# Four parts of 32 samples in every block of a recommendation kernel, six gathers a step

## The edit

All blocks are gathered in four parts, so each tile has 32 samples and 16 k. Gathers are spread six a step from step 4 on, instead of 39 in five steps. The sums over k go straight to `h_in`, and the partial sums with their finishing reductions leave. The right operands of layer 1 are made one position earlier, and so are the transposes.

```diff
-PARTS = [4, 4, 2, 1]
+PARTS = [4, 4, 4, 4]
-PE_RIGHT = {0: (13, 1), 1: (14, 1), 2: (0, 0), 3: (0, 0), 4: (2, 0), 5: (5, 0), 6: (8, 0), 7: (11, 0)}
-PE_ROWS = 14
+PE_RIGHT = {0: (13, 1), 1: (14, 1), 2: (0, 0), 3: (0, 0), 4: (1, 0), 5: (4, 0), 6: (7, 0), 7: (10, 0)}
+PE_ROWS = 13
 def gathers_of_step(s):
     todo = [(n, j) for n in range(GATHERED_FIRST, len(PART_LIST)) for j in range(gathers_in(n))]
-    done = [min(len(todo), (0, 2)[x] if x < 2 else 12 + 39 * (x - 2) // 5) for x in (s, s + 1)]
+    done = [min(len(todo), 2 * x if x < 2 else 8 * x - 6 if x < 4 else 6 * x + 2) for x in (s, s + 1)]
     return todo[done[0]:done[1]]
-        sums0 = sb("sums0", [P, TILES // 2, P], F32)
-        sums1 = sb("sums1", [P, TILES // 2, P], F32)
+        pick_f = sb("pick_f", [P, NPICK, P], F32)
-                pe.wait_ge(h_ready, (2 * PARTS_TO_FINISH - 1, 2 * PARTS_TO_FINISH)[c])
+                pe.wait_ge((summed0, summed1)[c], TILES // 2)
             def sum1(pair):
                 n, ns, _, _ = tile_place(2 * pair)
                 dve.wait_ge(z_ready, 2 * pair + 2)
-                to = h_in[:, 1, :] if PARTS[PART_LIST[n][0]] == 4 else None
                 at = part_columns(n)[0]
-                sum_over_k(z[:], ns, sums1[:, pair, 0:ns] if to is None else to[:, at:at + ns]) \
-                    .then_inc(summed1, 1)
+                sum_over_k(z[:], ns, h_in[:, 1, at:at + ns]).then_inc(summed1, 1)
-            def finish(pair, layer):
...
-                nc.vector.tensor_reduce(h_in[half, layer, at:at + ns], sums.rearrange("p t b -> p b t"), AX.X,
-                                        ALU.add).then_inc(h_ready, 1)
```

More of the change, by code:

```diff
@@ L175 @@
 DONE = contraction_counts()
-PARTS_TO_FINISH = sum(1 for m, _ in PART_LIST if PARTS[m] < 4)
 def build(nc, ids, bases, dense, table, w0_plain, w0_split, w1_plain, w1_split, b0, b1, wt1, bt1, wt2, bt2, wt3,
@@ L231, in build @@
         y_out = z[0:1, 0, :]
-        pick_f = sums1[:, 0:NPICK, :]
         flat = prod[:].rearrange("p r e c -> p (r e c)")
@@ L286, in build @@
         summed1 = sem("summed1")
-        h_ready = sem("h_ready")
         top_mm = sem("top_mm")
@@ L324, in _ @@
             sp.dma_start(factors[:], factors_c).then_inc(factors_in, 16)
-            sp.dma_start(pick_f, pick_c).then_inc(pick_in, 16)
+            sp.dma_start(pick_f[:], pick_c).then_inc(pick_in, 16)
             sp.dma_start(w1_s, w1_split).then_inc(w1_in, 16)
@@ L567, in _ @@
             dve.wait_ge(pick_in, 16)
-            nc.vector.tensor_copy(pick[:], pick_f).then_inc(picks, 1)
+            nc.vector.tensor_copy(pick[:], pick_f[:]).then_inc(picks, 1)
             dve.wait_ge(zeroed, 1)
@@ L606, in sum0 @@
                 dve.wait_ge(y_direct, 2 * pair + 2)
-                to = h_in[HID:P, 0, :] if PARTS[PART_LIST[n][0]] == 4 else None
                 at = part_columns(n)[0]
-                sum_over_k(y[HID:P], ns, sums0[HID:P, pair, 0:ns] if to is None else to[:, at:at + ns]) \
-                    .then_inc(summed0, 1)
+                sum_over_k(y[HID:P], ns, h_in[HID:P, 0, at:at + ns]).then_inc(summed0, 1)
             def sum1(pair):
@@ L681, in _ @@
                     sum0(s // 2 - 1)
-                if j == DVE_SUM0 + 1 and s % 2 == 0 and 2 <= s <= TILES:
-                    finish(s // 2 - 1, 0)
                 if j == DVE_SUM1 and s % 2 == 1 and 3 <= s <= TILES:
                     sum1((s - 3) // 2)
-                if j == DVE_SUM1 + 1 and s % 2 == 1 and 3 <= s <= TILES:
-                    finish((s - 3) // 2, 1)
                 for t in (s - 1, s):
@@ L695, in _ @@
             sum1(TILES // 2 - 1)
-            finish(TILES // 2 - 1, 1)
         @block.scalar
```

## The program it belongs to

```python
e = stack([tbl_f[ids[:, f]] for f in range(48)], axis=1)        # 512 x 48 x 32
x0 = xk = transpose(e, (0, 2, 1))                               # b, k, f
for i, (W, b) in enumerate(((W0, b0), (W1, b1))):
    cross = einsum('bkf,bkg->bkfg', x0, xk).reshape(512, 32, -1)
    z = relu(einsum('bkc,cd->bkd', cross, W) + b)               # d = 128
    if i == 0: xk, direct = split(z, 2, axis=2)
    else:      direct = z
    results.append(direct)
z = concatenate(results, axis=2).sum(axis=1)                    # sum over k
h = concatenate([z, dense_ctx], axis=1)
y = relu(relu(h @ W_top1 + b1) @ W_top2 + b2) @ W_top3
```

## The kernel as it stood

| | before |
|---|---|
| median of 3 runs, us | 1004.86 |
| profiled execution, time / span, us | 1002.86 / 1001.1 |
| TensorE matmul busy, us | 927.4 (93%) |
| VectorE busy, us | 869.7 (87%) |
| GpSimd busy, us | 800.4 (80%) |
| ScalarE busy, us | 550.3 (55%) |
| window 240 to 300 us: TensorE busy, granted clock | 57.39, 1.00 |
| window 300 to 360 us: TensorE busy, granted clock | 45.05, 0.89 |
| window 480 to 540 us: TensorE / GpSimd busy | 59.14 / 56.37 |
| window 780 to 840 us: TensorE / GpSimd busy | 60.00 / 40.75 |

### Profiler output for the unedited kernel

How to read it: one execution, slowest core, us unless ns; L and a number is a source line. 1 busy time by engine, 2 the same in 40 slices (tenths; PEclk the granted TensorE clock), 3 DMA queues, 4 the chain that set the end, 5 groups by cost and what they waited for, 6 DMA issues and landing times.

```text
span 1001.1 us, 10559 instructions
## 1 busy us (share of the span) xinstructions
PE 927.4 (93%) x3592; PEld 629.6 (63%) x3592; DVE 869.7 (87%) x786; ACT 550.3 (55%) x586; POOL 800.4 (80%) x455
## 2 busy tenths in 40 slices
PE   0579999999998599999999999999999999999988
PEld 0346766666665466666666766666666766767654
DVE  4359999989989399999999999999999999999981
ACT  1245655556555155556655555665656566565632
POOL 7668999999895699999999999997767667667751
PEclk9989999999999799999999999999999999999999
DMA  4616313343331232235333342233322322223000
GB/s 151 160 23 162 73 47 60 78 90 81 88 72 44 57 82 47 54 77 97 82 82 81 86 66 48 68 81 78 78 77 77 77 67 51 53 66 104 1 1 7
DMA packets 62310, 71.95 MB, mean 72 GB/s; under 512 B 28001, under 2 KB 31329, under 8 KB 62002
## 3 DMA queue, kind: packets, MB, share of 16 engines
q1 hardware_dynamic: 54834, 67.16, 27.8%
q0 software_dynamic: 6144, 3.16, 2.2%
q10 hardware_dynamic: 1280, 0.97, 0.4%
HBM read 65.74 MB, written 3.15 MB: 69 GB/s over the span
## 4 chain that ended last, share of the span: by engine, by line
PE 59%; POOL 25%; DMA 3%; issue 3%; DVE 3%; ACT 3%; SPq 2%; POOLq 0%; ACTq 0%; DVEq 0%
PE acc L478 18%; POOL prod_lo L390 18%; PE acc L500 12%; PE acc L489 11%; PE acc L490 10%; POOL grouped L382 6%; PE right L458 4%; PE right L433 2%; DVE prod L662 2%; ACT prod_hi L722 2%; POOL rows L382 2%; DMA x_dram<-x_full 1%; SPq L307 1%; DMA rows<-grouped 1%; ACT xs L714 1%
## 5 line engine op out<-in xcount | busy, mean ns | idle before, releaser
L390 POOL TENSOR_TENSOR prod_lo<-prod,prod_hi 128x1024 fp32r<-128x1024 f32 x256 | 613.1, 2399 | 123.1 <-ACT prod_hi L722 120.5
L662 DVE TENSOR_TENSOR prod<-right,left 128x1024 f32<-128x1024 f32 x416 | 493.0, 1217 | 70.2 <-PE right L458 57.7
L722 ACT CAST prod_hi<-prod 128x1024 fp32r<-128x1024 f32 x256 | 269.8, 1054 | 238.8 <-DVE prod L662 234.3
L500 PE MATMUL acc<-prod_lo,w_hi 128*128 128x512 f32 x768 | 305.0, 478 | 22.8 <-POOL prod_lo L390 22.7
L489 PE MATMUL acc<-prod_hi,w_hi 128*128 128x512 f32 x768 | 306.0, 398 | 14.2 <-issue 7.3
L478 PE MATMUL acc<-prod,w_full 128*128 128x512 f32 x640 | 303.6, 597 | 3.8 <-DVE prod L662 3.8
L490 PE MATMUL acc<-prod_hi,w_lo 128*128 128x512 f32 x768 | 302.4, 394 | 0.0
L500 PEld LDWEIGHTS acc<-prod_lo,w_hi 128*128 128x128 f32 x768 | 142.3, 189 | 125.4 <-issue 73.2
L478 PEld LDWEIGHTS acc<-prod,w_full 128*128 128x128 f32 x640 | 121.4, 190 | 95.9 <-issue 78.0
L489 PEld LDWEIGHTS acc<-prod_hi,w_hi 128*128 128x128 f32 x768 | 145.0, 189 | 56.4 <-issue 12.5
L382 POOL DMA_INDIRECT grouped<-in_tables,idx x144 | 140.2, 973 | 48.2 <-issue 24.7
(11 more groups left out here) (49 smaller groups left out, 283.7 us busy)
## 6 DMA issues: line engine op xcount, KB each, us to landing
left<-x_dram SPq DMA_DIRECT2D x189, 256.0 KB, 3.7
left<-x_dram SPq DMA_DIRECT2D x95, 80.0 KB
x_dram<-x_full SPq DMA_DIRECT2D x32, 96.0 KB, 1.9
grouped<-in_tables,idx POOLq DMA_INDIRECT x144, 2.5
prod<-in_w_split SPq DMA_DIRECT2D x2, 1024.0 KB, 7.7
rows<-grouped SPq DMA_DIRECT2D x30, 48.0 KB, 3.8
left<-x_dram ACTq DMA_DIRECT2D x3, 256.0 KB, 4.0
rows<-grouped SPq DMA_DIRECT2D x4, 192.0 KB, 6.6
```

The lines of the kernel that those rows point to most:

```text
L390: nc.gpsimd.tensor_tensor(prod_lo[:, n % SPLIT_RING], prod[:, RING_NO[s, j] % RING], prod_hi[:, n % SPLIT_RING].bitcast(F32), ALU.subtract) \
L500: last = nc.tensor.matmul(acc, w_hi[:, 2 * w + e, :], prod_lo[:, n % SPLIT_RING, e, :], start=False, stop=(final(s, j) and e == 1))
L662: nc.vector.tensor_tensor(prod[:, n % RING], r, two, ALU.mult).then_inc(multiplied, 1)
L722: nc.scalar.copy(prod_hi[:, n % SPLIT_RING], src).then_inc(hi_ready, 1)
```

## A guess before measuring

TensorE was taken to set the end, busy 927.4 of 1001.1 us. Stall -16, transposes +7.3 and other waits -2 made about -11 us net, so 993.5 us was predicted, range 989 to 999.

## Measured

The edit saved 2.6% of the run time.

The changed kernel takes 977.57 us (median of 4 runs, 976.71 to 979.71) against 1004.29 us before, a ratio of 0.9737 (95% interval 0.9717 to 0.9757): 26.7 us faster. Forecast were 993.5 us and a range of 989 to 999; the direction was right, and the gain is more than twice the one forecast.

The account below looks back on a forecast made before the run.

Parts of the forecast that it names:

- a gather that waited for its buffer: Step 9: GpSimd's gather of part 8 waits 17.09 us, TensorE 14.1; with six gathers a step this vanishes, about -16 us.
- TensorE was taken to set the end everywhere: Whole kernel: TensorE, busy 927.4 of 1001.1 us, sets the end, so only holes in its work and added work count.
- other waits for low halves: TensorE's waits for GpSimd outside the large hole, 8.6 us: 2 to 4 us come back, steps 22 to 27 may return 1.
- The transposes: Blocks 2 and 3: sixteen small transposes a tile instead of eight or four add 8 x 0.43 + 8 x 0.49 = +7.3 us.
- The finishing sums: VectorE: the last of the removed sums runs beside the first top matmuls, so removing them gains nothing.
- The risk named, rows that come too late: TensorE waits for rows at several of twelve parts, a few us each, then half clock: about 1010 us; slower 0.08.

## Looking back

### Why the prediction had the direction right and the size wrong

**The main cause was named rightly: a gather that waited for its buffer.** GpSimd runs gathers and low halves in one program order. The gather of part 8 waited 17.09 us for the copy of part 6 out of its buffer, the low halves behind it came late, and TensorE stood for 14.14 us. With four half buffers in place of two whole ones, so that a gather waits for the copy of the part four back, and nothing else changed, the kernel went from 1005.05 to 984.54 us: 20.5 of the change's 26.7 us. The forecast was 16 us, from TensorE's 14.1 us wait and 1.9 us at half clock. For the step that this wait hit it was right: from one layer-1 activation to the next, which is how a step is measured here, that step took 45.15 us and its neighbours 28.97, 16.2 us more. The forecast left out the same wait one part earlier, 2.59 us before the gathers of part 7, which made that step 31.39 us, 2.4 us too long. Together they are 18.6 us; the other 1.9 of the 20.5 us lie between the medians and the profiled executions, and no trace places them.

**The step that failed: TensorE was taken to set the end everywhere, and the gain outside the stall was taken from its recorded waits.** The prediction counted 8.6 us of other waits for low halves (22.7 - 14.1) and expected 2 to 4 us of these back, less 1. All of them went, and more was lost than they show. With the stall gone, the earlier positions of right operands and transposes alone gave 13.3 us (984.54 to 971.22), where TensorE's list of waits for low halves shows 6.4 us. In the changed kernel the steps with gathers, outside the stall and block 3, became about 9.8 us shorter, net of more transposes in block 2. TensorE's records show such a wait short or not at all, because a matmul's record lasts 0.40 us while the next starts 0.23 us later:

```profile
161.03 0.39 PE L490 MATMUL acc<-prod_hi,w_lo 128*128 128x512 f32 x1
161.81 0.73 PE L500 MATMUL acc<-prod_lo,w_hi 128*128 128x512 f32 x2 [0.40 <-POOL prod_lo L390]
```

This matmul of the kernel before starts 0.78 us after the one before it and not 0.23, so 0.55 us late, and 0.40 us is recorded. So from 180 to 240 us TensorE was shown busy 59.16 of 60 us, 1.4% short, while its step could be 2.8% shorter (28.97 to 28.17 us). The Trainium skill, in "Perfetto Trace Analysis", section "Identifying the Most-Contended Engine", says that the matmul busy share does not tell well how close a kernel is to its limit, because pipelined instructions look smaller in the trace. It names the busy share of weight loads as one of two measures to use instead. The trace agrees that the matmul share misleads, though here it made TensorE look busier than it was; weight loads rose from 40.60 to 42.22 us in that window, 4.0%. A second sign on the page before was the chain that ended last: 25% of it lay on GpSimd, against 2% after.

**What made the steps long was two things together, and either alone nearly removes it.** The two are eight gathers a step, which leave GpSimd no slack, and transposes that come late for it. In a step of eight gathers of the kernel before, GpSimd was busy for 26.8 us and idle for 0.16 us before each gather, 28.1 us in all, and once a step it waited some 0.76 us more for a high half: nearly the whole 28.97 us. The traces follow that wait back to the transposes: ScalarE wrote this high half behind two copies of x, which waited for the transposes of a tile. In block 2, with eight transposes a tile, the wait was some 0.3 us and the step 28.55 us. With transposes and right operands one position earlier the wait was gone, and steps of eight gathers took 28.17 us with the old parts, and 28.31 us in the changed kernel with two spare gathers a step added (982.59 us in all). With six gathers at the old positions GpSimd had slack, and steps took 28.26 us (983.32 us in all); with both remedies, in the changed kernel, they take 28.18 us. The prediction named both remedies, fewer gathers and earlier positions, but put them at some 2 us net. VectorE's wait for right operands also fell with the positions alone, from 42.4 to 21.5 us. The rows point to the transposes, but no run moved these without the right operands.

**The transposes: the sum came out nearly right by luck, one price was too low, and the place was half wrong.** The prediction added 0.43 us a tile in block 2 and 0.49 in block 3, from busy times, 7.3 us in all. In the chain the price of block 2 holds (0.43 us), but in block 3 sixteen transposes and the matmul behind them take 1.45 us against 0.67 us for four: 0.78 us, in part because that matmul's successor starts 0.43 us later and not 0.23. Against the kernel before, the changed kernel lost 5.1 us in block 3 and nothing in block 2, since there GpSimd had held the steps at about 28.55 us. Against the kernel with four half buffers and the new positions, but the old parts and gather rate (971.22 us), it takes 6.3 us more in block 3's steps and 1.2 us more in block 2's, where GpSimd kept half of that kernel's steps long: 7.5 us, near the forecast because one price was too low and the other applied to half of the steps. The changed kernel is 6.4 us slower than that one. In the changed kernel no gather waits for a copy, as the prediction worked out for six gathers a step; the small transposes of the four parts that go with them made this a dearer way than more half buffers. Neither six gathers with the old parts nor the new parts with the old rate was tried.

**The finishing sums: small, but not nothing.** The prediction held them to be off the path. That is so of the last one, but in the chain of the kernel before another one lies among the products of the last step, where no new layer-0 work is left:

```profile
962.35 1.05 DVE h_in L631
963.40 0.03 issue
963.43 2.36 DVE prod L662 x2
```

The last interval between layer-1 activations fell from 23.50 to 21.75 us with the change, and was 22.81 us where only the stall and the positions were changed: 1.06 us for the sums.

**The risk named, rows that come too late, did not come:** TensorE waits for rows once, before its first tile.

In sum, by the traces: -20.2 us in the two steps of the stall, of which 18.6 are the stall itself, -8.2 in other steps with gathers, +5.1 in block 3, -2.1 in the last steps, and +2.1 at the start and the end, which is -23.2 us (1001.1 to 977.9). The 1.4 us at the end go with the first matmuls of the dense tower at a lower granted clock (0.95 on average from 960 to 977 us, against 1.00 in the last 17 us before). The kernel with the half buffers alone had as long an end (21.95 us) and that with the positions too had not (20.30), so it is not put down to the change.

### What to carry to other kernels

Where an engine runs transfers and arithmetic in one order, a wait for a buffer stops all that hangs on the arithmetic: compare the rate at which parts are asked for with the rate at which buffers come free, and try another half buffer before changing the tiling. Measure what a stage loses by the interval of something that happens once a step, against the same step where the suspected load is absent; TensorE's list of waits gave 6.4 of 13.3 us here. Look also for the engine with no slack in a step, gaps before its instructions included: here it was GpSimd, and one wait of 0.76 us on it made steps of eight gathers 0.8 us longer. When one change has two remedies for the same wait in it, try each alone: the second may bring little, and may have a price, here 6.4 us.

### What was not expected of the hardware

Sixteen 32x32 transposes issue 0.064 us apart (1.02/16), eight 64x64 ones 0.074 (0.59/8) and four 128x128 ones 0.11 us apart (0.44/4). The matmul behind the sixteen or the eight holds TensorE 0.43 us, the one behind the four 0.23. GpSimd took 3.54 us for a gather and a low half: 0.97 us, 2.40 us and 0.16 us idle before the gather. Two gathers more a step, 2.3 us of GpSimd's time, lengthened a step by only 0.14 us at the earlier positions, because with six gathers GpSimd waited about as long, 2.3 us a step, for high halves; with eight it was full, 28.3 of 28.31 us.
